# State-space stage: whole-sequence scans, with the state turned to [time, channel] for the product by C

**Profile.** How to read it: one execution, slowest core, us unless ns; L and a number is a source line. 1 busy time by engine, 2 the same in 40 slices (tenths; PEclk the granted TensorE clock), 3 DMA queues, 4 the chain that set the end, 5 groups by cost and what they waited for, 6 DMA issues and landing times. The chain is left out here.

```text
span 4278.3 us, 56849 instructions
## 1 busy us (share of the span) xinstructions
PE 3176.0 (74%) x13088; PEld 2088.0 (49%) x13088; DVE 3209.0 (75%) x6899; ACT 2256.1 (53%) x4306; POOL 2557.9 (60%) x2867
## 2 busy tenths in 40 slices
PE   3268888888888888863480499998999899821594
PEld 2133434434434334423360178777777788721473
DVE  5549989999999999988463177877877878864364
ACT  2245545555555555531370277877877777700573
POOL 3335555555555555546551587887887877537463
PEclk6578889998998999885695599999999999955897
DMA  4533333333333333323353100000000000021465
GB/s 150 176 103 96 96 96 95 106 103 97 109 102 95 96 106 96 92 95 100 122 173 106 34 1 12 5 9 13 5 9 7 10 8 3 6 63 48 162 205 201
DMA packets 219485, 343.38 MB, mean 80 GB/s; under 512 B 31165, under 2 KB 163191, under 8 KB 212760
## 3 DMA queue, kind: packets, MB, share of 16 engines
q1 hardware_dynamic: 149612, 238.52, 19.0%
q10 hardware_dynamic: 51628, 82.65, 5.3%
q0 software_dynamic: 17920, 18.79, 1.5%
HBM read 218.15 MB, written 125.45 MB: 80 GB/s over the span
## 5 line engine op out<-in xcount | busy, mean ns | idle before, releaser
L787 POOL TENSOR_TENSOR mb_dbu<-mb_du,mb_bb 128x375 f32<-128x375 f32 x1024 | 935.3, 916 | 730.0 <-DVE mb_hs L868 627.6
L636 PE MATMUL mb_py<-mb_hc,mb_ident 128*128 128x375 f32 x2048 | 946.4, 567 | 223.5 <-DVE mb_hc L860 117.3
L749 ACT ACTIVATE mb_da<-mb_dt,mb_a_neg 128x375 f32<-128x375 f32 x1024 | 585.6, 575 | 648.1 <-DVE mb_hs L868 619.7
L636 PEld LDWEIGHTS mb_py<-mb_hc,mb_ident 128*128 128x128 f32 x2048 | 376.0, 210 | 535.3 <-DVE mb_hc L860 336.2
L2055 POOL TENSOR_TENSOR at_pr<-at_pr,at_gs 125x750 f32<-125x750 f32 x384 | 552.3, 1438 | 30.2
L860 DVE TENSOR_TENSOR mb_hc<-mb_hs,mb_cb 128x375 f32<-128x375 f32 x1024 | 533.7, 522 | 45.2 <-PE mb_cb L625 44.6
L868 DVE TENSOR_TENSOR_SCAN mb_hs<-mb_da,mb_hs,mb_dbu 128x375 f32<-128x375 f32 x512 | 507.0, 990 | 45.8 <-ACT mb_da L749 45.4
L868 DVE TENSOR_TENSOR_SCAN mb_hs<-mb_da,mb_dbu 128x375 f32<-128x375 f32 x512 | 474.4, 929 | 18.4 <-issue 11.6
L1974 DVE TENSOR_REDUCE at_mx<-at_sc 125x1 f32<-125x750 f32 x384 | 357.5, 931 | 156.4 <-PE at_sc L1760 155.7
L1966 DVE TENSOR_TENSOR at_plo<-at_pt,at_phi 125x375 fp32r<-125x375 f32 x768 | 384.0, 541 | 72.0 <-ACT at_phi L1861 65.0
L1772 PE MATMUL at_pt<-at_ident,at_pr 125*125 125x125 f32 x2304 | 355.7, 289 | 29.7 <-DVE at_plo L1966 15.7
(11 more groups left out here) (238 smaller groups left out, 5962.7 us busy)
## 6 DMA issues: line engine op xcount, KB each, us to landing
mb_bb<-brow SPq DMA_DIRECT2D x128, 750.0 KB, 5.1
f_w<-wsp SPq DMA_DIRECT2D x50, 1024.0 KB, 5.1
xs<-mb_zero ACTq DMA_DIRECT2D x32, 1560.0 KB
wsp<-tok_whl SPq DMA_DIRECT2D x32, 512.0 KB, 4.0
f_xr<-xs SPq DMA_DIRECT2D x50, 260.0 KB, 2.7
n_h<-h SPq DMA_DIRECT2D x24, 375.0 KB
h<-n_h ACTq DMA_DIRECT2D x24, 375.0 KB
tok_wraw<-in_f_W SPq DMA_DIRECT2D x32, 256.0 KB, 4.8
```

The costliest lines, as they stand in the source:

```text
L636: nc.tensor.matmul(py[:, c, 0:H], ident[:], hc[:, j % 4], start=(n == 0), stop=(n == D_STATE - 1)).then_inc(summed, 1)
L749: nc.scalar.activation(da[:, j % 2, 0:H], dt[:, d, c, k * H:(k + 1) * H], ACT.Exp, scale=a_neg[:, d, c, n:n + 1]).then_inc(da_ready, 1)
L787: nc.gpsimd.tensor_tensor(dbu[:, j % 4], du[:, d, c, k * H:(k + 1) * H], bb[:, g % 4, n % BN], ALU.mult).then_inc(dbu_ready, 1)
```

**Timings so far.**

| | before |
|---|---|
| median of 3 runs | 4289.07 us (4278.94 to 4289.23) |
| profiled execution, its own time | 4280.21 us |
| span of its profile | 4278.3 us |
| busy PE / DVE / ACT / POOL, whole span | 3176.0 / 3209.0 / 2256.1 / 2557.9 us |
| 900 to 1400 us, inside the stage: PE / DVE / ACT / POOL busy of 500 us | 434.97 / 465.28 / 262.83 / 284.45 us |
| granted TensorE clock in that stretch | 0.91 of full speed |

**Task.**

```python
dt, Bm, Cm = jnp.split(proj, [DT_RANK, DT_RANK + D_STATE], axis=-1)
dt = softplus(einsum('blr,dr->bld', dt, W_dt) + b_dt)
A = -exp(A_log)
def step(h, inp):
    dt_t, B_t, C_t, u_t = inp
    dA = exp(dt_t[..., None] * A)
    h = dA * h + dt_t[..., None] * B_t[:, None, :] * u_t[..., None]
    y = einsum('bdn,bn->bd', h, C_t)
    return (h, y)
y = ys + xc * D_skip
y = y * silu(z)
return einsum('ble,de->bld', y, W_out)
```

**Patch.** A unit is now one state and one group over all 750 steps: 32 units per sequence. The state is kept in a ring of 8 units. After both groups of a state n are scanned, TensorE transposes them in six blocks of 125 steps into three PSUM tiles (g = 0, 1, 2), each [125 steps, 2 blocks, 256 channels]. C, turned in the same way into `ct`, is now one scalar per partition. Of the 48 tiles of a sequence VectorE takes 24, and multiplies and adds each in two instructions of 256 elements into `acc`. ScalarE scales the other 24, also in two instructions of 256 each; GpSimd adds 21 of these into `acc2` in one instruction of 512 elements each. At the end TensorE turns `acc` and `acc2` back and adds them. The broadcast of C, the product `hc`, the sum by identity and the split of B and C rows are gone. z gets a scratch tile and its own silu late in the sequence, so the function tables are switched twice a sequence more; the projections use one PSUM bank in place of two.

```diff
-    UNITS = 2 * D_STATE * NG
+    UNITS = D_STATE * NG
-    BN = 4
+    BN = 2
+    def mine(n):
+        return (0, 2) if n % 2 == 0 else (1,)
+    def theirs(n):
+        return (1,) if n % 2 == 0 else (0, 2)
+    D_BANKS = [(n, g) for n in range(D_STATE) for g in mine(n)]
+    A_BANKS = [(n, g) for n in range(D_STATE) for g in theirs(n)]
+    ADDS = [(n, g) for n, g in A_BANKS if n > 1]
...
+        dbu = m.sb("dbu", [128, 4, L])
+        hs = m.sb("hs", [128, RING, L])
+        da = [m.ps(f"da{s}") for s in range(2)]
+        ht = [m.ps(f"ht{s}", (128, 2, NG, 128)) for s in range(3)]
+        pj = m.ps("pj", (128, 512))
...
+            def turn_h(s, n, fresh):
+                pe.wait_ge(scanned, UNITS * s + 2 * n + 2)
+                for g in range(3):
...
+                    for kk in range(2):
+                        for c in range(NG):
+                            last = nc.tensor.transpose(ht[i % 3][0:T, kk, c], hs[:, (2 * n + c) % RING, (2 * g + kk) * T:(2 * g + kk + 1) * T],
+                                                       ident[:])
+                    last.then_inc(turned, 1)
...
+            def scale_h(s, x, par):
...
+                for kk in range(2):
+                    dst = tmp[:, ADDS.index((n, g)) % 3, kk] if n > 1 else acc2[:, par, 2 * g + kk]
+                    last = nc.scalar.activation(dst, ht[g][0:T, kk], ACT.Copy,
+                                                scale=ct[:, par, 2 * g + kk, n:n + 1])
...
+            def add_h(s, x, par):
...
+                dst = acc2[:, par, 2 * g:2 * g + 2]
+                nc.gpsimd.tensor_tensor(dst, dst, tmp[:, x % 3], ALU.add).then_inc(added, 1)
...
-                    nc.gpsimd.tensor_tensor(dbu[:, j % 4], du[:, d, c, k * H:(k + 1) * H],
-                                            bb[:, g % 4, n % BN], ALU.mult).then_inc(dbu_ready, 1)
+                    nc.gpsimd.tensor_tensor(dbu[:, j % 4], du[:, d, c], bb[:, g % 4, n % BN], ALU.mult).then_inc(dbu_ready, 1)
...
+            def take_h(s, x, par):
...
+                    if n > 1:
+                        last = nc.vector.scalar_tensor_tensor(acc[:, par, k], ht[g][0:T, kk], by, acc[:, par, k], ALU.mult, ALU.add)
+                    else:
+                        last = nc.vector.tensor_scalar(acc[:, par, k], ht[g][0:T, kk], by, None, ALU.mult)
...
-                    nc.vector.tensor_tensor(hc[:, j % 4], hs[:, n, c], cb[:, j // 2 % 2, k:k + H], ALU.mult).then_inc(hc_ready, 1)
...
-                    nc.vector.tensor_tensor_scan(hs[:, n, c], da[:, j % 2, 0:H], dbu[:, j % 4],
-                                                 0.0 if k == 0 else hs[:, n, c, H - 1:H],
-                                                 ALU.mult, ALU.add).then_inc(scanned, 1)
+                    nc.vector.tensor_tensor_scan(hs[:, j % RING], da[j % 2][:].rearrange("p a b -> p (a b)")[:, 0:L], dbu[:, j % 4],
+                                                 0.0, ALU.mult, ALU.add).then_inc(scanned, 1)
+                    for x in due(j, 3, D_BANKS):
...
+                            take_h(q, x, d)
```

More of the change, by code:

```diff
@@ L394, in stage_mamba, with due, places @@
     NG = 2
-    UNITS = 2 * D_STATE * NG
+    UNITS = D_STATE * NG
     SEQS = 2 * B
-    BN = 4
+    BN = 2
     X_ROWS = 96
[L399 to L404, removed]
+    RING = 8
+    ROWS_AT = 22
+    BANKS = 3 * D_STATE
+    def mine(n):
[5 more added lines that the diff above has]
+    ADDS = [(n, g) for n, g in A_BANKS if n > 1]
+    ND, NA, NS = len(D_BANKS), len(A_BANKS), len(ADDS)
+    def due(j, lag, banks):
+        return [x for x, (n, g) in enumerate(banks)
+                if (2 * n + lag + [m for m, _ in banks[:x]].count(n)) % UNITS == j % UNITS]
+    PRO, PER = 16, 22
+    SLOT = dict(tap=(0, 2, 8, 9), fin=(4, 5, 6, 7), out=(10, 11), xp=(12, 13), ct=(14, 15), dt=(16, 17, 18, 19), z=(20, 21, 22, 23))
+    def places(first, more):
+        order = []
+        if more:
+            order += [("tap", 0), ("tap", 1)]
+        if not first:
+            order += [("fin", f) for f in range(4)]
+        if more:
+            order += [("tap", 2), ("tap", 3)]
+        if not first:
+            order += [("out", 0), ("out", 1)]
+        if more:
+            order += [("xp", 0), ("xp", 1), ("ct", 0), ("ct", 1)] + [("dt", x) for x in range(4)] + [("z", x) for x in range(4)]
+        return {x: n for n, x in enumerate(order)}
     with ExitStack() as ctx:
@@ L448, in stage_mamba @@
         SOFT = 3 * NG
[L451 to L456, removed]
         def uses(q):
-            return PRO - 1 + PER * q
+            return PRO if isinstance(q, int) and q == 0 else 2 * PRO - PER + PER * q
         def run(eng, turn):
@@ L468, in run, with timed, halfcols @@
             turn(SEQS - 1, 1, False, False)
[L472 to L475, removed]
+        def timed(first, more, q, makers, lag):
+            at = {}
+            for (kind, x), n in places(first, more).items():
+                if kind in makers:
+                    at.setdefault(SLOT[kind][x] + lag, []).append(lambda kind=kind, x=x, n=n: makers[kind](uses(q) + n, x))
+            return at
+        def halfcols(g):
+            return slice(g * H, (g + 1) * H)
         block = m.block()
@@ L534, in _, with proj_tap, proj_z, proj_x @@
             pe.wait_ge(ident_made, 2)
-            pe.wait_ge(picks, 1)
             pe.wait_ge(taps, D_CONV * 2)
-            pe.wait_ge(pads, 1)
+            pe.wait_ge(pads, 2)
             def free(n):
[L541 to L561, removed]
+                if not (isinstance(n, int) and n == 0):
+                    pe.wait_ge(pj_read, n)
+            def proj_tap(n, x, e):
+                t, g = x // 2, x % 2
+                free(n)
+                for k in range(D_CONV):
+                    last = nc.tensor.matmul(pj[:, 0:H], w_tap[:, e, k, t * 128:(t + 1) * 128], xs[:, e, g * H + k:g * H + k + H],
+                                            start=(k == 0), stop=(k == D_CONV - 1))
+                last.then_inc(pj_done, 1)
+            def proj_z(n, x, e):
+                t, g = NG + x // 2, x % 2
+                free(n)
+                nc.tensor.matmul(pj[:, 0:H], w_in[:, e, t * 128:(t + 1) * 128], xs[:, e, PAD + g * H:PAD + (g + 1) * H],
+                                 start=True, stop=True).then_inc(pj_done, 1)
+            def proj_x(n, g, f, e):
                 if g == 0:
@@ L565, in proj_x, with turn_c, proj_dt, turn_y @@
                 for c in range(NG):
-                    last = nc.tensor.matmul(pj[0:X_ROWS, par, 0:H], w_x[:, e, c], u[:, e, c, g * H:(g + 1) * H],
+                    last = nc.tensor.matmul(pj[0:X_ROWS, 0:H], w_x[:, e, c], u[:, e, c, halfcols(g)],
                                             start=(c == 0), stop=(c == NG - 1))
                 last.then_inc(pj_done, 1)
-            def proj_dt(n, par, e, c, g):
+            def turn_c(n, x):
                 free(n)
-                nc.tensor.matmul(bank(par), w_dt[64:96, e, c * 128:(c + 1) * 128], xp[64:96, g * H:(g + 1) * H],
-                                 start=True, stop=True).then_inc(pj_done, 1)
-            def proj_out(n, par, s, d, k):
+                for k in range(3):
+                    last = nc.tensor.transpose(pj[0:T, k * 128:(k + 1) * 128], xp[:, (3 * x + k) * T:(3 * x + k + 1) * T], ident[:])
+                last.then_inc(pj_done, 1)
+            def proj_dt(n, x, e):
+                c, g = x // 2, x % 2
+                free(n)
+                nc.tensor.matmul(pj[:, 0:H], w_dt[64:96, e, c * 128:(c + 1) * 128], xp[64:96, halfcols(g)],
+                                 start=True, stop=True).then_inc(pj_done, 1)
+            def turn_y(n, x, s, par):
+                k, c = x // 2, x % 2
+                if x == 0:
+                    pe.wait_ge(d_read, ND * s + ND)
+                    pe.wait_ge(added, NS * s + NS)
+                free(n)
+                for jk in range(3):
+                    for p, part in enumerate((acc, acc2)):
+                        last = nc.tensor.matmul(pj[:, jk * T:(jk + 1) * T], part[:, par, 3 * k + jk, c], ident[0:T, 0:T],
+                                                start=(p == 0), stop=(p == 1))
+                last.then_inc(pj_done, 1)
+            def proj_out(n, k, s, par):
                 pe.wait_ge(yv_ready, 4 * s + 2 * k + 2)
@@ L578, in proj_out @@
                 for c in range(NG):
-                    last = nc.tensor.matmul(bank(par), w_out[:, d, c], yv[:, k, c], start=(c == 0), stop=(c == NG - 1))
+                    last = nc.tensor.matmul(pj[:, 0:H], w_out[:, par, c], yv[:, k, c], start=(c == 0), stop=(c == NG - 1))
                 last.then_inc(pj_done, 1)
+            def turn_h(s, n, fresh):
+                pe.wait_ge(scanned, UNITS * s + 2 * n + 2)
+                for g in range(3):
+                    i = 3 * n + g
+                    if not (fresh and i < 3):
+                        was = (n - 1) % D_STATE, g
+                        if was in D_BANKS:
```

(132 more changed lines are left out.)

183 lines of the change are left out of this document (71 added, 112 removed).

**Forecast.** GpSimd, at about 85 us per sequence, was to be the new limit just ahead of VectorE; 5 us for hold-ups made 90. The gain, 16 × (100.5 − 90) = 168 us, less about 15 us, gave some 4135 us, range 4040 to 4270.

**After the run.** The edit cost 3.8% of the run time.

| | before | after |
|---|---|---|
| median | 4284.13 us of 4 runs | 4449.07 us of 4 runs (4446.57 to 4452.06) |
| ratio | | 1.0385, 95% interval 1.0367 to 1.0404 |
| profiled execution, its own time (span) | 4280.21 us (4278.3) | 4447.74 us (4445.8) |
| 900 to 1400 us: PE / DVE / ACT / POOL busy of 500 us | 434.97 / 465.28 / 262.83 / 284.45 | 343.49 / 376.61 / 302.92 / 364.80 |
| granted TensorE clock there | 0.91 | 0.72 |

The kernel became slower by 3.85%. The last line of the table tells where: the scans take 130.6 us longer, the stage's start 18.2 us, and the work behind the last scan 17.0 us; together 165.8 us, against 164.9 us between the medians.

What follows compares the result with a forecast made beforehand.

Steps and rivals of the forecast that it cites:

- VectorE alone would set about 81 us per sequence: Stage loop: scans about 56 us and PSUM reads 20 us replace 94.7 us; VectorE alone would set about 81 us.
- GpSimd needs about 85 us and becomes the new limit: Stage loop, per sequence: 32 products at 58.7 us and 21 additions at 26.3 us put GpSimd just ahead of VectorE.
- way to slower: GpSimd dearer at width: 105 us per sequence, kernel near 4360 us; held less likely, with 0.14 for slower overall.
- ScalarE stays near 70 us: Stage loop: ScalarE's work per sequence, scaled from its 575 ns, stays near 70 us.
- I add 5 us for this: Per sequence: 5 us for scans held up by two exponential buffers, extra table switches and the single projection bank.
- The sum: Stage loop: GpSimd's about 85 us plus the 5 us for held-up scans, 90 us per sequence in place of 100.5.
- about 15 us for a longer tail and start: Stage's start and end: about 15 us taken off the 168 us gain of the 16 sequences.

**Why the prediction was wrong.**

The main cause of the slowdown is that ScalarE, TensorE and VectorE hold each other up in program order while the next sequence's projections run. ScalarE stands still for a tap result (a projection of the next sequence through the convolution taps) that is late on TensorE, and the exponential that VectorE needs stands behind that read: in one place of the trace, around 990 us, the tap's matmuls began some 2.8 us late, behind transposes, and then took 4.72 us. Per sequence VectorE waited 23.7 us for exponentials, against 3.3 us before. Putting these projections ahead of the transposes of the state in TensorE's program, with the same instructions, brought the kernel from 4449.07 to 4318.72 us; before the change it was 4284.13. That is most of the slowdown, and 130 of the 314 us by which the forecast missed; for the rest the waits are measured, but no run took them away. In the last sequence, which has no next one to prepare, the 32 units took 83.7 us in place of 109.6, with 18 us less idle time and 8 us less work on VectorE.

Point by point:

- "VectorE alone would set about 81 us per sequence": right. It was busy 376.61 us for 146 scans, so 82.5 us; before, 465.28 us for 313 units, 95.1 us. The long scan took 1711 ns against an estimate of 1750, the read of 256 elements 465 ns with some overlap, against 420.
- "GpSimd needs about 85 us and becomes the new limit": its size is right, 80.0 us (364.80 us for 146 scans), at 1678 ns for a product and 1353 ns for an addition. But it was no limit in the loop: it waited 29.8 us per sequence for VectorE's scans. The forecast's way to slower, GpSimd at 105 us, did not come about, and the kernel became slower all the same by another way.
- "ScalarE stays near 70 us": 66.4 us (302.92 us for 146 scans). Right, and beside the point: it did not lack time but stood still with work in hand.
- "I add 5 us for this", the surcharge for exponentials that are held up: this is the step that failed. It named the two exponential buffers and the single projection bank, and then gave them 5 us per sequence as a flat surcharge. The sum, 90 us with 81 of VectorE's work, left VectorE 9 us of idle time; it was idle for 27.0 us per sequence, (500 − 376.61) × 32/146 in the stretch from 900 to 1400 us, of which 23.7 were for exponentials. So a sequence took 82.5 + 27.0, with rounding 109.6 us, where 90 had been forecast, and 16 times 19.6 us is 314 us, in effect the whole of the miss (4449 − 4135). That it fits so closely is luck: the loop grew by 15 us less than this gives (130.6 us longer, where 168 us shorter had been forecast), the start and end by 20 us more than allowed, and the median before was 5 us lower than the one that the forecast began from. The 5 us were not worked out from any row. The order in the two programs would have shown more: ScalarE reads a projection one slot behind TensorE, 3.4 us, where the kernel before left five slots (the `+ 5` in `IN_EV`), 7.9 us by 1.571 us each, and two banks; TensorE reaches that slot only behind transposes which wait for VectorE, while ScalarE, by its two buffers, may run at most two scans ahead.
- "about 15 us for a longer tail and start": it was 17.0 us for the tail and 18.2 us for the start, 35 in all. At the end, the four turns back, the closing products and the output follow one another through the one bank, and at the start z now comes behind dt through the same bank, with table switches of its own, ahead of the first exponential.

What stays open: even with the taps first, VectorE still waited 16.6 us per sequence, and the kernel was 0.96% slower than before. The largest waits of ScalarE for other engines' results that are left in that trace are those for transposes (12.3 us per sequence) and for dt (5.4 us), but no run took them away alone. Later reads of the projections by ScalarE moved the wait on to the transposes: 4349.08 us with reads one slot later, 4359.9 us with that and the taps first, and 4543.14 us with the taps first and reads two slots later, ahead of ScalarE's scaling. In every order tried here the kernel stayed above the one before. Whether a second bank for the projections would free the loop was not tried; of the change's PSUM tiles the exponentials take four banks, the turned state three and the projections one.

**What to carry to other kernels.**

When the busy sum of the busiest engine falls but the work passes through more engines (here VectorE's fell from 95.1 to 82.5 us per sequence), price the hand-offs from the program order: for each in-order engine write down what it waits for at each step, what stands behind that wait, and how far ahead its buffers let it run. Engines that once were loosely coupled and now wait for each other within one unit can cost whole units: here 27 us of idle time in a sequence of 32 units of 3.4 us, where 9 had been allowed. A stretch without the interleaved work, such as the last turn of a loop, shows what the loop could do, once the work that is missing there is taken into account.

**What the runs showed of the hardware that was not expected.**

- TensorE's granted clock and the kernel's time went separate ways: 0.72 with the change, 0.90 with every transpose made twice (one run), and the same time within 0.2%. At 0.60 the last sequence's 16 units from 2011.62 us on ran without a stall. The eight records of one tap took 4.72 us at 0.57, behind 3.6 us (986.0 to 989.6) in which TensorE had been busy for 1.78 us at 0.50; those of the next took 2.79 us at 1.00.
- The scan of 750 steps took 1711 ns where 375 took 930: 781 ns for 375 more, 2.08 ns per step, and about 150 ns fixed. So halving the number of scans saved little: 54.8 us per sequence in place of 61.3.
- GpSimd's product of 750 elements took 1678 ns in this stage, though products of 768 had taken 1917 and 2323 ns in the next one; the rate came from the stage itself (917 ns for 375), and it held.
- Some of VectorE's elementwise work on SBUF became dearer in the change, which the forecast did not count: between 900 and 1400 us the product of y and the gate (375 elements) took 873 ns in place of 543, the sum that makes dt (750 elements) 1708 ns in place of 1217, the product du 1306 ns in place of 1146. That is some 2.6 us per sequence. The product of y and the gate took 0.55 us behind the last scan, while GpSimd had no work (2059.41 us), and 1.47 us at 980.82 us, while a GpSimd product ran from 980.37 to 981.88; what causes it was not tested.
